# Linear attention: the work behind each projected tile, moved one tile along

**Profiler page.** The page is one execution under the profiler, slowest core; times in us unless marked ns, Lnnn a source line. Parts: engine busy times, 40 slices in busy tenths (PEclk is TensorE's granted clock), DMA queues, the critical chain, the costliest instruction groups (busy, mean ns, idle before and its releaser), DMA issues.

```text
span 1042.0 us, 17501 instructions
## 1 busy us (share of the span) xinstructions
PE 955.0 (92%) x5716; PEld 757.3 (73%) x5716; DVE 632.7 (61%) x1723; ACT 516.6 (50%) x1746; POOL 406.3 (39%) x353
## 2 busy tenths in 40 slices
PE   5899999999998997889989999879999999899998
PEld 3778878788786874667756665557777777688998
DVE  7666666666665135233255666667666664379997
ACT  3555556555554001232257657336666665335664
POOL 4232322324231001000055447557666654255664
PEclk9999999999999997688999999989999999989999
DMA  5210111101104106100000000000020101000000
GB/s 154 89 46 31 35 48 35 48 28 35 48 8 142 47 1 216 42 1 1 1 1 1 2 1 2 0 1 1 2 80 3 41 1 41 1 1 1 12 10 20
DMA packets 12153, 33.24 MB, mean 32 GB/s; under 512 B 2680, under 2 KB 7800, under 8 KB 11136
## 3 DMA queue, kind: packets, MB, share of 16 engines
q1 hardware_dynamic: 12096, 32.50, 9.3%
HBM read 31.45 MB, written 1.05 MB: 31 GB/s over the span
## 4 chain that ended last, share of the span: by engine, by line
PE 73%; DVE 15%; ACT 6%; issue 3%; POOL 2%; DVEq 0%; DMA 0%; ACTq 0%; POOLq 0%
PE bank L1686 12%; PE bank L2141 6%; PE bank L2047 6%; PE bank L1803 5%; PE bank L2082 4%; PE bank L2203 3%; PE bank L1721 3%; PE bank L2117 3%; PE bank L2106 3%; PE bank L1697 3%; PE bank L2095 3%; PE bank L1709 3%; PE bank L1928 2%; PE bank L2127 2%; PE bank L1991 2%
## 5 line engine op out<-in xcount | busy, mean ns | idle before, releaser
L668 POOL TENSOR_TENSOR norm<-norm,half 128x16 f32<-128x16 f32 x16 | 46.4, 2901 | 213.3 <-DVE norm L859 213.3
L1686 PE MATMUL bank<-W_hi,H_hi 128*128 128x512 f32 x256 | 111.2, 435 | 1.1 <-issue 1.1
L903 DVE TENSOR_TENSOR work<-bank,work 128x256 f32<-128x256 f32 x128 | 54.0, 422 | 93.9 <-ACT work L1357 86.9
L1686 PE MATMUL bank<-W_hi,H_lo 128*128 128x512 f32 x256 | 102.0, 398 | 0.0
L1686 PE MATMUL bank<-W_lo,H_hi 128*128 128x512 f32 x256 | 101.5, 396 | 0.0
L640 POOL TENSOR_TENSOR ln_r<-ln_var,half 128x2 f32<-128x2 f32 x24 | 16.7, 698 | 206.8 <-DVE ln_var L809 206.6
L1357 ACT ACTIVATE work<-bank 128x128 f32<-128x128 f32 x128 | 35.3, 276 | 116.6 <-PE bank L1686 116.5
L744 POOL TENSOR_TENSOR work<-work,l_rc 128x512 f32<-128x512 f32 x64 | 65.4, 1045 | 67.1 <-DVE l_rc L1146 67.1
L706 POOL TENSOR_TENSOR work<-work,a_rc 128x512 f32<-128x512 f32 x64 | 65.2, 1040 | 53.4 <-DVE a_rc L1079 53.2
L774 POOL TENSOR_TENSOR U_lo<-big,U_hi 128x256 fp32r<-128x256 f32 x96 | 70.2, 752 | 38.4 <-ACT U_hi L1599 38.4
L1554 ACT ACTIVATE work<-bank,l_nm 128x256 f32<-128x256 f32 x128 | 58.9, 472 | 49.5 <-DVE l_nm L1140 49.2
(11 more groups left out here) (237 smaller groups left out, 2681.7 us busy)
## 6 DMA issues: line engine op xcount, KB each, us to landing
HN<-in_w_head SPq DMA_DIRECT2D x15, 512.0 KB, 3.1
work<-in_qkv_b SPq DMA_DIRECT2D x16, 192.0 KB, 3.1
o_w<-in_o_w SPq DMA_DIRECT2D x1, 2048.0 KB, 7.9
o_w<-in_wo_T SPq DMA_DIRECT2D x1, 2048.0 KB, 12.6
big<-in_wq SPq DMA_DIRECT2D x1, 2048.0 KB, 18.4
big<-in_e_gu SPq DMA_DIRECT2D x1, 2048.0 KB, 9.0
work<-in_wkc SPq DMA_DIRECT2D x1, 1536.0 KB, 8.1
X<-in_x SPq DMA_DIRECT2D x4, 256.0 KB, 4.4
```

What stands on the lines that cost most here:

```text
L668: nc.gpsimd.tensor_tensor(norm[:, 1, :], norm[:, 0, :], half[:, :], ALU.pow).then_inc(ss_pow, 1)
L903: nc.vector.tensor_tensor(qk_tok[:, t % 4, :], PJ[t % 3][:, 0:2 * D0], qkv_b[:, j, 0:2 * D0], ALU.add)
L1686: ins = mm(PJ[t % 3][:, :], x_part[:, k, cols], w_part[:, j, k, :], start=(k == 0 and m == 0), stop=(k == KT - 1 and m == 2))
```

**Starting point.**

- median of 3 runs: 1041.69 us (1038.86 to 1041.93)
- profiled execution: 1043.87 us, span 1042.0 us
- mean granted TensorE clock: 0.961
- TensorE matmul busy: 955.0 us (92%)
- TensorE weight load busy: 757.3 us (73%)
- VectorE busy: 632.7 us (61%)
- ScalarE busy: 516.6 us (50%)
- GpSimd busy: 406.3 us (39%)
- L1686 (projections), share of the chain that ended last: 12%

**Reference program.**

```python
hs = layernorm(x)                                  # [4, 256, 256]
q = (hs @ q_w.T + q_b).reshape(B, L, 16, 128)      # k and v alike
beta = softplus(hs @ b_w.T + b_b)
qn, kn = l2norm(q / scale), l2norm(k / scale)
gv = beta[..., None] * v
# per chunk of 64 positions, mask = decay where pos_j <= pos_i
attn = einsum('bnhid,bnhjd->bnhij', qc, kc)
out = einsum('bnhij,bnhjd->bnhid', attn * mask, gvc)
x = x + (out * silu(hs @ og_w.T)) @ o_w.T + o_b
```

**Patch.** In each of the four programs the work on a head's query/key transposes comes behind the next tile. TensorE: `turn_queries` behind tiles 3, 5, 7 and tile 1 of the next head (2, 4, 6 and 0 before), `scores` behind tile 2, `turn_head` behind tiles 3 and 4; `values` stays behind tiles 5 and 6. VectorE: the two `mask_scores` behind tiles 3 and 4. ScalarE: `columns` behind tiles 4 and 6 and tiles 0 and 1 of the next head, `weights_hi` behind tile 2, `head_out` behind tile 5. Nothing is computed otherwise.

```diff
@@ -916,8 +916,9 @@
                         norms_of(h - 1, 1 - j)
                     if after and t == 2:
                         scale_of(h - 1)
+                    if after and t == 3:
                         mask_scores(h - 1, 0)
-                    if after and t == 3:
+                    if after and t == 4:
                         mask_scores(h - 1, 1)
                     if after and t in (6, 7):
                         gate_out(h - 1, 1 - j, t - 6, after > 1)
@@ -1358,13 +1359,15 @@
                                          scale=0.5).then_inc(tanh_done, 1)
                     if t:
                         squares(h, j, t - 1, after)
-                    if t in (3, 5, 7):
-                        columns(h, (t - 3) // 2)
+                    if t in (4, 6):
+                        columns(h, (t - 4) // 2)
                     if after and t == 0:
+                        columns(h - 1, 2)
+                    if after and t == 1:
                         columns(h - 1, 3)
-                    if more and t == 1:
+                    if more and t == 2:
                         weights_hi(h + 1, 1 - j, after)
-                    if after > 1 and t == 4:
+                    if after > 1 and t == 5:
                         head_out(h - 2)
                 squares(h, j, NT - 1, after)
 
@@ -1384,7 +1387,8 @@
                     head_columns(2 * i + j, j, 2, True)
             head_columns(H0 - 2, 0, 2, True)
             head_columns(H0 - 1, 1, 2, False)
-            columns(H0 - 1, 3)
+            for n in (2, 3):
+                columns(H0 - 1, n)
             head_out(H0 - 2)
             head_out(H0 - 1)
 
@@ -1733,15 +1737,15 @@
                 for t in range(NT):
                     project_tile(h, j, t, after)
                     if after:
-                        if t == 0:
+                        if t == 1:
                             turn_queries(h - 1, 3, after)
-                        if t == 1:
+                        if t == 2:
                             scores(h - 1, after > 1)
                         if t in (5, 6):
                             values(h - 1, 1 - j, t - 5, after > 1)
-                        if t in (2, 3) and after > 1:
-                            turn_head(h - 2, t - 2)
-                    if t in (2, 4, 6):
+                        if t in (3, 4) and after > 1:
+                            turn_head(h - 2, t - 3)
+                    if t in (3, 5, 7):
                         turn_queries(h, t // 2 - 1, after)
 
             pe.wait_ge(consts, 1)
```

**Outcome.** The kernel now needs 0.67% more time.

The changed kernel takes 1049.38 us (median of 10 runs, 1044.15 to 1050.95) against 1041.82 us for the kernel before in the same comparison: ratio 1.0067, 95% interval 1.0042 to 1.0091. It is 7.6 us slower by the medians, 7.0 by the ratio.

A forecast was written before the change was run, and what follows sets the result against it. TensorE was taken to set the pace: 22 us of new waits, less 15.4 of removed waits and about 2 more, gave +4.6 us on 1041.7. Likeliest 1046.3 us, range 1040 to 1051; slower by over 0.3% given 0.66.

The forecast's parts named there:

- TensorE sets the pace of this stage: In the heads' stage TensorE's weight loads follow with hardly a gap; GpSimd's square root row recurs every 18.4 us, once per head.
- two waits per head of the query/key transposes for VectorE would go: Transposes' waits for VectorE's bias add of the tile just projected vanish: about 0.55 us each, 15.4 us for all 28.
- A new wait for the output copy: First value product behind tile 5 waits for ScalarE's first output copy: 1.75 us, about 1.6 unhidden, 14 heads, 22 us.
- About 2 us for the first heads and for one group of transposes less that stands alone: Saving of about 2 us from a few waits of the first heads and one transposes' group less standing alone.
- The other chains: Columns copied behind tiles 0 and 1 of the next head, scale and masks: some tenths of a microsecond slack, adding nothing.
- The sum, 4.6 us: Whole kernel: 22 - 15.4 - about 2 = +4.6 us on 1041.7, likeliest 1046.3 us.
- The other side: ScalarE reaches the copies earlier, new wait under 1 us, the 15 us removed win: about 1034 us; faster given 0.10.

**Why the prediction was right in direction and mechanism, and where its sum was off.**

Main cause of the outcome: the change moves ScalarE's copies of the output transposes behind the tanh and squares of tile 5, but leaves the first value product, which overwrites the bank that the first copy reads, straight behind the projection of tile 5. TensorE then stands 1.89 us in each of 14 heads. With the value products moved one tile later as well the kernel took 1024.3 us instead of 1049.4; with only the copies moved back behind tile 4, 1029.2 us; and the kernel before with only the copies moved one tile later took 1069.0 us instead of 1041.7.

- **TensorE sets the pace of this stage, and two waits per head of the query/key transposes for VectorE would go: right.** The weight loads of the kernel before show it:

```profile
205.70 0.19 PEld L1686 LDWEIGHTS bank<-W_hi,H_lo 128*128 128x128 f32 x1
206.87 0.42 PEld L1697 LDWEIGHTS bank<-ident,work 128*128 128x128 f32 x4 [0.98 <-DVE work L904]
207.26 0.19 PEld L1686 LDWEIGHTS bank<-W_hi,H_hi 128*128 128x128 f32 x1
...
214.66 0.19 PEld L1686 LDWEIGHTS bank<-W_hi,H_lo 128*128 128x128 f32 x1
215.40 0.42 PEld L1697 LDWEIGHTS bank<-ident,work 128*128 128x128 f32 x4 [0.55 <-DVE work L904]
215.79 0.19 PEld L1686 LDWEIGHTS bank<-W_hi,H_hi 128*128 128x128 f32 x1
```

Loads of a projection start 0.23 us apart, so the next one was due at 205.93 and at 214.89. The projection behind the transposes began 1.33 and 0.90 us after that, where a block without a wait takes 0.55. The two waits thus hold TensorE up by 0.78 and 0.35 us, 1.13 us per head and 15.8 us for 14 heads; 15.4 us were forecast for all of them. With nothing else in the way a head takes 18.38 - 1.13 = 17.25 us, and 17.30 us is what it took in the kernel without either kind of wait.

- **A new wait for the output copy, 1.6 us in each of 14 heads, 22 us: right in kind, 11% too small.** The loads came 1.89 us late and not 1.75, because the copy was taken to end, and to be seen by TensorE, 0.1 us sooner than it was; and only 0.12 us of it is hidden, where the value product's loads run closer together behind the wait. That leaves 1.77 us per head, 24.8 us. This was the larger miss.
- **About 2 us for the first heads and for one group of transposes less that stands alone: half wrong.** Head 1 did gain, 1.6 us by GpSimd's root rows (16.8 us instead of 18.4). But the number of groups that stand alone is the same in both kernels, two per head: before, those behind tile 4 and behind tile 0 of the next head; after, those behind tile 7 and behind tile 1.
- **The other chains keep some tenths of a microsecond of slack and add nothing: right in what they add, wrong in the slack of one.** The column copy ahead of the scores had none left: the loads of the scores came 0.07 us late. That cost nothing, as they then took 1.92 us instead of 1.98. Nothing else on TensorE waits in the steady heads.
- **The sum, 4.6 us:** with the measured terms it is 24.8 - 15.8 - 1.6 = 7.4 us. The loop's heads went from 18.38 to 19.04 us, 9.3 us over 14 of them, less the gain of head 1; the stage grew by 8.0 us, and the medians by 7.6. The range held it and the direction was right, but the forecast was 3 us low, out of two large terms that cancel in the main (24.8 and 15.8 us): the miss of 11% in the wait for the copy is 2.8 of these 3 us.
- **The other side, named as a new wait under 1 us and about 1034 us:** with the copies behind tile 4 the wait is 0.58 us and the time 1029.2 us.

The rival reading, that the value product waits for VectorE's masks, is what the row of the weight loads says (25.0 us, mask L876). It is wrong. With the masks alone put back by a tile they were ready earlier, and the kernel took 1066.9 us instead of 1049.4; with the masks left where they had been in the kernel before and only the copies moved, the same wait appeared, at 2.40 us. The mask named is the second one, which the first value product does not need; it happens to end within a microsecond of the load.

The run with only the masks put back also showed what moving them avoids. VectorE adds the bias of tile 4 behind the second mask in it, ScalarE's squares wait for that, and the output copy waits in ScalarE's queue behind the squares: 0.5 us per head. It does so only where a step of VectorE's scale took 2.2 to 2.4 us beside GpSimd's work on the next weights; in the last head, which has no such work, each step took 0.17 us and the wait was 1.49 us, as in the changed kernel. Wherever the first value product of a steady head waited, ScalarE's copy, held up in ScalarE's own order, was what it waited for, and not its mask.

In the changed kernel's trace the first output transposes ended at 206.92 us, and their copy began only behind tile 5's tanh and squares, at 211.37, although ScalarE had stood idle for 1.41 us up to 208.78, waiting for an earlier instruction of its own. The Trainium skill, "Perfetto Trace Analysis", section "Sequencer Loop", describes each engine as taking one instruction after the other and waiting there for its semaphores; the trace agrees with it.

**What to carry to other kernels.**

When pieces of a software pipeline are moved along, list for every shared buffer who must read it before who overwrites it, in each engine's own order, and move both ends together: one call left behind cost 25 us here and hid a gain of 17. Where two rows name different releasers for one wait, look up in the program which semaphore value is waited for, and compare the end of just that instruction with the start; then move the suspect alone. Where a forecast is the difference of two large terms, size each by the block that follows (start to start), not by the idle time of a row.

**What the runs showed of the hardware.**

TensorE's clock can fall in a wait of 2 us or soon behind it. With 1.5 us of idle in the matmul rows (changed kernel) the granted clock stayed at 1.00 from 60 to 330 us; with 2.0 us (masks put back) it fell to 0.50 in seven of 14 heads (the product behind the wait took up to 2.07 us), and in the kernel before with late copies in two; each such head took 1.6 us longer. In one of these two, the product at 145.39 still took 1.15 us, and the clock was 0.50 from 147 to 149, when TensorE had been at work again for about 1.5 us. The length of the wait alone does not decide it: with the masks put back the product at 99.47 us, behind a wait of 2.00, took 2.05 us, and those at 120.64 and 79.92, behind waits of 2.03 and 2.32, took 1.15. The Trainium skill, "TensorE: Matmul & The Clock Gate", section "Part 1: The HAM clock gate (the "warmup" mystery)", says that activity monitoring sets the clock, with half rate (1.2 GHz) as the state of an idle array; the 0.50 of the row agrees.

A small VectorE operation can take the time of a GpSimd one beside it. The last step of the scale, 8 elements per partition, takes 0.17 us by itself and took 2.19 in the changed kernel:

```profile
205.21 2.39 POOL L646 TENSOR_TENSOR W_lo<-HN,W_hi 128x1024 fp32r<-128x1024 f32 x1 [0.52 <-ACT W_hi L1314]
...
205.44 2.19 DVE L869 TENSOR_TENSOR norm<-norm,beta 128x8 f32<-128x8 f32 x1
```

Both end within 0.03 us of each other. In the kernel with the value products later, VectorE began that step 0.05 us before GpSimd did, and took 0.17 us. It accounts for the 17 us by which VectorE's busy time rose in the changed kernel (14 heads at 2.0 us, less 0.8 us each that another step of the scale lost in the same way before, are 17 us), and none of the loss: in the changed kernel's last head, without GpSimd's operation, the step took 0.17 us, and the value product waited 1.93 us by its loads' row, as in the other heads. The Trainium skill, "SBUF — State Buffer", section "SBUF: two separate sides", has this as a lock on a port pair that GpSimd shares with VectorE operations of two SBUF inputs; whichever starts first holds it for the whole instruction. The two ends, and the step that began first and was not slowed, agree with it.
